# Output projection with the heads' scaling behind the products, a buffer for each block, and the last stage's first normalised rows made in it

## What was changed

In the projection, transposes now read the rows as loaded. A tile's product of each head goes to its own half of a PSUM bank, and VectorE multiplies each with the head's reciprocal root and adds it to the residual in place (the residual is loaded into y). Each of the 8 blocks has its own buffers for o, y, mean2 and rms; the loop over blocks is unrolled. After block 1's residual VectorE takes the moments of block 0's result, and after block 3's it writes its normalised rows to a buffer that stays resident (t.xn). The second mixture skips its own moments, root and normalisation of that block (`given`), and waits for the loaded rows at its residual. The other stages use the same resident buffer for tiles of their own. The core of the diff:

```diff
 class Prep:
-    def __init__(self, q, j, use, dense=None, sparse=None):
+    def __init__(self, q, j, use, dense=None, sparse=None, given=False):
         self.q, self.j, self.use, self.dense, self.sparse = q, j, use, dense, sparse
+        self.given = given
 def mixed_ffn(nc, t, new_sem, tag, pick_dram, consts_dram, down_dram, src, dst, xs, ys, zeroed, w_dram=None):
@@ -198,7 +199,7 @@
         mean_var = sb("mean_var", [P, TPB, 2])
         var_eps = sb("var_eps", [P, TPB])
         rstd = sb("rstd", [P, TPB])
-        xn = sb("xn", [P, TPB, D])
+        xn = t.xn
         xT = sb("xT", [P, KK, BLK])
         x_hi = sb("x_hi", [P, 2, KK, BLK], BF16)
         x_lo = sb("x_lo", [P, 2, KK, BLK], BF16)
@@ -363,7 +364,7 @@
         blocks = [Block(i % 2, i, FT * i, i // 2) for i in range(NB)]
         sparse_preps = [Prep(1 + i, 1, i, sparse=i) for i in range(NS_)]
-        dense_preps = [Prep(0, 0, 0, dense=blocks[0]), Prep(1 + NS_, 1, NS_, dense=blocks[1])]
+        dense_preps = [Prep(0, 0, 0, dense=blocks[0], given=not first), Prep(1 + NS_, 1, NS_, dense=blocks[1])]
         for i in range(2, NB):
             dense_preps.append(Prep(NS_ + i, i % 2, i // 2 + (NS_ if i % 2 else 0), dense=blocks[i]))
@@ -517,6 +518,9 @@
         @block.gpsimd
         def _(pool):
             def root(p):
+                if p.given:
+                    pool.sem_inc(rstd_ready, 1)
+                    return
                 pool.wait_ge(var_ready, p.q + 1)
                 nc.gpsimd.tensor_tensor(rstd[:, :], var_eps[:, :], t.minus_half[:, 0:TPB], ALU.pow)\
                     .then_inc(rstd_ready, 1)
@@ -995,6 +999,9 @@
             V = nc.vector
             def moments(p):
+                if p.given:
+                    dve.sem_inc(var_ready, 1)
+                    return
                 dve.wait_ge(x_loaded[p.j], 16 * (p.use + 1))
                 for tt in range(TPB):
                     own.done(V.bn_stats(stats[:, tt, :], x_in[:, p.j, tt, :]))
@@ -1006,6 +1013,9 @@
                 V.tensor_scalar(var_eps[:, :], mean_var[:, :, 1], EPS, None, ALU.add).then_inc(var_ready, 1)
             def normalize(p):
+                if p.given:
+                    dve.sem_inc(xn_ready, 1)
+                    return
                 dve.wait_ge(rstd_ready, p.q + 1)
                 if 2 <= p.q <= NS_ + 1:
                     dve.wait_ge(row_lo, p.q - 1)
@@ -1171,6 +1181,8 @@
                     V.tensor_tensor(lo, whole, hi, ALU.subtract).then_inc(w_cut, 1)
             def residual(b):
+                if dense_preps[b.blocks].given:
+                    dve.wait_ge(x_loaded[b.j], 16)
                 dve.wait_ge(down_done, b.tiles + (FT + 3))
                 for n in range(2):
                     mine = x_in[:, b.j, 2 * n:2 * n + 2, :]
@@ -1659,7 +1671,7 @@
         w, wT, w_norm = fast.w, fast.wT, fast.w_norm
         cols = sb("cols", [P, UNITS, QKV])
         rows = sb("rows", [P, UNITS, 2 * D + RATES])
-        o = sb("o", [P, UNITS, D])
+        o = t.xn
         arena = sb("arena", [P, UNITS, 5, 3 * BLK], BF16)
         small = sb("small", [P, UNITS, 4, 3 * HEADS])
         g_norm = sb("g_norm", [P, UNITS, 3 * HEADS], BF16)
@@ -2147,171 +2159,192 @@
 def project(nc, t, new_sem, o_in, x1, w_proj, o_weight, x2):
-    GROUP = 4
     with ExitStack() as ctx:
         def sb(name, shape, dt=F32):
             return ctx.enter_context(nc.sbuf_tensor(f"proj_{name}", shape, dt))
+        def pb(name):
+            return ctx.enter_context(nc.psum_tensor(f"proj_{name}", [P, BLK], F32))
+
         def sem(name):
             return new_sem(f"proj_{name}")
         w = sb("w", [P, KK, D])
         gain = sb("gain", [P, 1])
-        o = sb("o", [P, GROUP, TPB, D])
-        x_in = sb("x_in", [P, GROUP, TPB, D])
-        y = sb("y", [P, GROUP, TPB, D])
+        o = sb("o", [P, NBLK, TPB, D])
+        y = sb("y", [P, NBLK, TPB, D])
         square = sb("square", [P, 2, TPB, D])
-        mean2 = sb("mean2", [P, 2, TPB * KK])
-        rms = sb("rms", [P, 2, TPB * KK])
+        mean2 = sb("mean2", [P, NBLK, TPB * KK])
+        rms = sb("rms", [P, NBLK, TPB * KK])
         oT = sb("oT", [P, 2, KK, BLK])
-        turn = [[ctx.enter_context(nc.psum_tensor(f"proj_turn{j}{kk}", [P, BLK], F32)) for kk in range(KK)]
-                for j in range(2)]
-        out = [[ctx.enter_context(nc.psum_tensor(f"proj_out{j}{n}", [P, 2, D], F32)) for n in range(2)]
-               for j in range(2)]
+        stats = sb("stats", [P, TPB, 6])
+        mean_var = sb("mean_var", [P, TPB, 2])
+        var_eps = sb("var_eps", [P, TPB])
+        rstd = sb("rstd", [P, TPB])
+        pad = sb("pad", [P, 1])
+        turn = [[pb(f"turn{j}{kk}") for kk in range(KK)] for j in range(2)]
+        out = [pb(f"out{tt}") for tt in range(TPB)]
         w_in = sem("w_in")
...
+        o_loaded = [sem(f"o_loaded{b}") for b in range(NBLK)]
+        x_loaded = [sem(f"x_loaded{b}") for b in range(NBLK)]
...
         squared = sem("squared")
         mean2_done = sem("mean2_done")
         rms_done = sem("rms_done")
-        o_scaled = sem("o_scaled")
         turned = sem("turned")
         oT_done = sem("oT_done")
         out_ps = sem("out_ps")
...
         y_done = sem("y_done")
...
         dve_own = sem("dve_own")
         block = ctx.enter_context(nc.Block())
-        def over(eng, stages, steps=(), strides=()):
...
         @block.sync
         def _(sp):
...
+            def load_o(b):
+                sp.dma_start(o[:, b, :, :], o_in[b]).then_inc(o_loaded[b], 16)
+
+            def load_x(b):
+                sp.dma_start(y[:, b, :, :], x1[b].rearrange("p (t d) -> p t d", t=TPB)).then_inc(x_loaded[b], 16)
+
+            load_o(0)
             sp.dma_start(gain[:, :], o_weight).then_inc(w_in, 16)
...
             sp.dma_start(w[:, :, :], w_proj.rearrange("p (k n) -> p k n", k=KK)).then_inc(w_in, 16)
...
+            load_o(1)
+            for b in range(NBLK):
+                load_x(b)
+                if b + 2 < NBLK:
+                    load_o(b + 2)
+            for b in range(NBLK):
+                sp.wait_ge(y_done, b + 1)
+                sp.dma_start(x2[b].rearrange("p (t d) -> p t d", t=TPB), y[:, b, :, :]).then_inc(stored, 16)
+            sp.wait_ge(stored, 16 * NBLK)
         @block.gpsimd
         def _(pool):
...
+            def roots(b):
                 pool.wait_ge(mean2_done, b + 1)
...
+                nc.gpsimd.tensor_tensor(rms[:, b, :], mean2[:, b, :], t.minus_half[:, 0:TPB * KK], ALU.pow)\
                     .then_inc(rms_done, 1)
-            over(pool, [roots])
+
+            for b in range(3):
+                roots(b)
+            pool.wait_ge(var_ready, 1)
+            nc.gpsimd.tensor_tensor(rstd[:, :], var_eps[:, :], t.minus_half[:, 0:TPB], ALU.pow)\
+                .then_inc(rstd_ready, 1)
+            for b in range(3, NBLK):
+                roots(b)
         @block.scalar
         def _(act):
...
+            def squares(b):
+                act.wait_ge(o_loaded[b], 16)
+                if b >= 2:
+                    act.wait_ge(mean2_done, b - 1)
+                nc.scalar.activation(square[:, b % 2, :, :], o[:, b, :, :], ACT.Square).then_inc(squared, 1)
+
+            def gains(b):
+                if b == 0:
+                    act.wait_ge(w_in, 32)
+                if b >= 2:
+                    act.wait_ge(out_ps, (b - 1) * TPB)
                 for kk in range(KK):
...
-            over(act, [squares, gains])
+                    act.wait_ge(turned, b * KK + kk + 1)
+                    nc.scalar.activation(oT[:, b % 2, kk, :], turn[b % 2][kk][:, :], ACT.Copy,
+                                         scale=gain[:, 0:1]).then_inc(oT_done, 1)
+
+            for b in range(NBLK):
+                squares(b)
+                gains(b)
         @block.tensor
         def _(pe):
...
-                pe.wait_ge(o_scaled, b + 1)
+            def turns(b):
+                pe.wait_ge(o_loaded[b], 16)
                 for kk in range(KK):
+                    if b >= 2:
+                        pe.wait_ge(oT_done, (b - 2) * KK + kk + 1)
                     for tt in range(TPB):
...
+                        ins = nc.tensor.transpose(turn[b % 2][kk][:, tt * P:(tt + 1) * P],
+                                                  o[:, b, tt, kk * P:(kk + 1) * P], t.ident[:, :])
                     ins.then_inc(turned, 1)
...
+            def products(b):
+                if b == 0:
+                    pe.wait_ge(w_in, 32)
+                pe.wait_ge(oT_done, b * KK + KK)
                 for tt in range(TPB):
+                    if b >= 1:
+                        pe.wait_ge(out_read, (b - 1) * TPB + tt + 1)
                     for kk in range(KK):
-                        ins = nc.tensor.matmul(out[j % 2][tt // 2][:, tt % 2, :],
...
-                                               start=(kk == 0), stop=(kk == KK - 1))
...
-            over(pe, [turns, products])
```

(152 more changed lines are left out.)

## The computation

```python
def _L0_attn_ref(x, ...):
    ...
    (_, _, _), out = jax.lax.scan(step, (w0b, w1b, w2b), (qc, kc, vc, l0c, l1c, l2c))
    out = out.transpose(1, 0, 2, 3).reshape(bh, l, HEAD_DIM)          # HEAD_DIM = 128, two heads
    out = out * jax.lax.rsqrt(jnp.mean(out * out, axis=-1, keepdims=True) + 1e-05) * onorm_w
    out = out.reshape(b, H, l, HEAD_DIM).transpose(0, 2, 1, 3).reshape(b, l, d)
    return out @ W_proj

x = x + 0.5 * _L0_ffn_ref(_layernorm(x), ...)
x = x + _L0_attn_ref(_layernorm(x), ...)
x = x + 0.5 * _L0_ffn_ref(_layernorm(x), ...)
```

## The kernel as it stood

| what | value |
|---|---|
| time, median of 3 runs (lowest to highest) | 2313.24 us (2311.0 to 2313.93) |
| profiled execution: its own time, its span | 2313.72 us, 2311.8 us |
| busy over the span: TensorE, VectorE, ScalarE, GpSimd | 87%, 71%, 51%, 34% |
| granted TensorE clock, mean over the span | 0.964 |
| output projection, first load issued to last residual add | 1520.63 to 1604.8 us |
| first load of the last stage, its first transposes | 1608.42 us, 1616.78 us |

### One profiled run, no edit

How to read it: one execution, slowest core, us unless ns; L and a number is a source line. 1 busy time by engine, 2 the same in 40 slices (tenths; PEclk the granted TensorE clock), 3 DMA queues, 4 the chain that set the end, 5 groups by cost and what they waited for, 6 DMA issues and landing times. The chain is left out here.

```text
span 2311.8 us, 45080 instructions
## 1 busy us (share of the span) xinstructions
PE 2015.0 (87%) x15568; PEld 1338.3 (58%) x15568; DVE 1634.2 (71%) x3677; ACT 1182.4 (51%) x2232; POOL 796.4 (34%) x645
## 2 busy tenths in 40 slices
PE   6989998889996884889899899744899999889998
PEld 3646665556564553667777677533565665555655
DVE  6786676667874773788888888723567676666885
ACT  3543235553322674888888888721342334654322
POOL 3435750007641442233222332211231763003661
PEclk9999999999998996999999999967899999999999
DMA  4551118982214444111111110042020114994120
GB/s 173 197 181 59 57 41 185 213 189 58 62 37 160 164 155 156 35 45 41 41 43 47 46 41 24 13 143 104 19 65 27 40 50 92 215 213 125 54 65 25
DMA packets 249554, 213.82 MB, mean 92 GB/s; under 512 B 154252, under 2 KB 213204, under 8 KB 249392
## 3 DMA queue, kind: packets, MB, share of 16 engines
q1 hardware_dynamic: 226352, 173.82, 27.2%
q0 software_dynamic: 18432, 21.07, 3.2%
q10 hardware_dynamic: 4608, 16.78, 1.8%
HBM read 93.99 MB, written 113.34 MB: 90 GB/s over the span
## 5 line engine op out<-in xcount | busy, mean ns | idle before, releaser
L825 PE MATMUL ffn_gu<-ffn_x_hi,w_cut 128*128 128x512 bf16 x1920 | 615.2, 382 | 5.6 <-ACT ffn_sg L647 3.1
L647 ACT ACTIVATE ffn_sg<-ffn_gu 128x512 f32<-128x512 f32 x240 | 143.0, 596 | 538.6 <-PE ffn_gu L825 538.5
L1860 ACT ACTIVATE scan_arena<-scan_ps 128x512 bf16<-128x512 f32 (+4 forms) x640 | 329.5, 579 | 77.6 <-PE scan_ps L1930 49.9
L825 PE MATMUL ffn_gu<-ffn_x_lo,w_cut 128*128 128x512 bf16 x960 | 366.8, 382 | 0.0
L563 POOL DMA_INDIRECT ffn_arena<-ys,ffn_r_idx x192 | 205.9, 1072 | 459.6 <-DMA ys<-ffn_slot_temps 368.8
L863 PE MATMUL ffn_out<-w_cut,ffn_h_hi 128*128 128x256 bf16 x1920 | 327.4, 273 | 19.2 <-DVE ffn_h_lo L1164 18.6
L1149 DVE TENSOR_TENSOR ffn_su<-ffn_sg,ffn_gu 128x512 f32<-128x512 f32 x240 | 164.6, 686 | 216.8 <-PE ffn_gu L825 207.6
L825 PEld LDWEIGHTS ffn_gu<-ffn_x_hi,w_cut 128*128 128x128 bf16 x1920 | 190.4, 99 | 211.8 <-issue 11.0
L863 PE MATMUL ffn_out<-w_cut,ffn_h_lo 128*128 128x256 bf16 x960 | 261.6, 272 | 0.0
L1930 PE MATMUL scan_ps<-scan_arena 128*128 128x128 bf16 x2688 | 238.8, 220 | 13.5 <-ACT scan_arena L1860 9.5
L555 POOL DMA_INDIRECT xs<-ffn_arena,ffn_r_idx x192 | 197.8, 1030 | 128.4 <-issue 85.3
(11 more groups left out here) (255 smaller groups left out, 3831.2 us busy)
## 6 DMA issues: line engine op xcount, KB each, us to landing
ys<-ffn_slot_temps SPq DMA_DIRECT2D x128, 256.0 KB, 3.0
xs<-ffn_arena ACTq DMA_DIRECT2D x32, 512.0 KB, 2.8
cols<-qkv_cols SPq DMA_DIRECT2D x8, 1536.0 KB, 5.4
ffn_slot_temps<-ffn_w_dram SPq DMA_DIRECT2D x12, 768.0 KB, 4.6
rows<-qkv_rows SPq DMA_DIRECT2D x8, 1036.0 KB, 8.6
scan_rows<-rows SPq DMA_DIRECT2D x32, 259.0 KB, 2.9
scan_cols<-cols SPq DMA_DIRECT2D x32, 256.0 KB, 2.7
ffn_slot_temps<-down_s_dram SPq DMA_DIRECT2D x16, 384.0 KB, 3.5
```

Of the source, the lines that this page charges most:

```text
L647: nc.scalar.activation(sg[:, f % 2, :], g_ps[f % 2][:, :], ACT.Silu)\
L825: ins = nc.tensor.matmul(out[:, :], w(v, f, a, kk), xp[:, b.j, kk, :], start=(kk == 0 and n == 0), stop=(kk == KK - 1 and n == 2))
L1860: return nc.scalar.activation(out, in_, ACT.Copy, scale=scale)
```

## On the chip

New time over old: 0.9857, so faster.

| what | before | after |
|---|---|---|
| time, median (lowest to highest) | 2313.34 us (2311.0 to 2313.93), 4 runs | 2279.76 us (2278.7 to 2281.13), 4 runs |
| ratio, 95% interval | | 0.9857 (0.984 to 0.9874) |
| profiled execution: its own time, its span | 2313.72 us, 2311.8 us | 2278.9 us, 2277.1 us |
| ahead of the projection's first load | 1520.63 us | 1518.32 us |
| projection, first load issued to last add done | 84.15 us | 55.11 us |

The kernel is 33.6 us faster by the medians. Between the two spans (34.7 us) the projection gives 29.04 us, the start of the last stage 4.39; 2.31 come from the stages ahead, where the change does no more than place some tiles in a shared buffer, and 1.0 are given back behind.

The account below looks back on a forecast made before the run. The prediction took VectorE to bound the changed projection, at 5.1 to 5.3 us a block. Saving 29 us there and 7.5 us at the last stage's start, together 36 to 37, gave 2277 us, range 2268 to 2287.

Parts of the forecast that it names:

- VectorE becomes the limit: Output projection: VectorE needs 5.1 to 5.3 us a block, more than TensorE's 3.5 for products and 1.1 for transposes.
- the projection saves 29 us: Output projection: its end, last residual add included, moves to about 1575 to 1576 us, 29 us saved.
- the first block's products end at about 1537: Projection's opening at the halved clock: transposes of 1.97 us and products of about 7 end near 1537 us.
- eight scaled adds: Projection, VectorE: eight dependent operations of 256 columns at a pitch of 0.46 us take 3.7 us a block.
- the loads keep ahead: Projection's loads: at 380 GB/s, 8 MB need about 23 us and land ahead of their use.
- each block waits round a chain: Projection before: blocks run one after another, each waiting round mean, GpSimd root, scaling, transposes, products, sum; no engine full.
- the gain comes from taking root and scaling out of it: Projection: without root and scaling ahead, first transposes can start about 1524.5 us, where they started at 1530.43.
- the last stage starts its transposes 7.5 us sooner: Last stage's start: the path from load to transposes is gone; they start about 1609.3 where they started at 1616.78.
- moments and normalising cost 3.6 us in the projection: Projection: making the last stage's first rows there adds 3.6 us, less one mean.
- The way named for a slower outcome: Projection: clock stays halved, nothing overlaps, about 11.6 us a block; ends 18 us later, 2324 us in all; slower: chance 0.02.

## Looking back

### Why the prediction was right, and where it missed

The time was forecast at 2277 us (2268 to 2287) and came out at 2279.76, a saving of 33.6 us where 36 to 37 were forecast. Main cause of the outcome: the output projection shrank from 84.15 to 55.11 us, most of it because TensorE and VectorE no longer take turns. Before, VectorE's program order put the scaling of block 2 behind the sum of block 0, so that it started 7.4 us after its root was ready, and TensorE stood for that scaling. The kernel before with nothing but this order changed (each sum one place later) took 2295.44 us against 2311.66, and its projection 66.42 us: 17.7 of the 29.0 us. The other 11.3 us come from the exposed openings at blocks 0 and 4. At block 0 it is 7.8 us: 17.7 to the first products where the changed kernel needs 9.9. At block 4, 12.4 us passed between the last sum of one turn of four and the next products; by subtraction that part gave 3.5 us net, as the changed kernel's blocks are longer (5.25 us where the reordered one needs 4.1) and it has 3.9 us of extra work. These two parts were not tested one by one.

- That VectorE becomes the limit, at 5.1 to 5.3 us a block: right. A block took 5.25 us, with VectorE busy 92 to 94%.
- That the projection saves 29 us: right, 29.04, in part by luck. The forecast had the first block's products end at about 1537, which is 16.4 us after the first load. Its named terms, rows at 1524.5, 1.97 us of transposes and 7 of products, reach only 1533.5; 3.5 us go unnamed. In the trace the products began 4.0 us after the first transposes were done, as TensorE first waited for block 1's rows and transposed those, and took 4.9 us in place of 7; they ended 14.8 us after the first load and the first block's sums, which the forecast left out, at 15.9. These differences cancelled to half a microsecond. The terms behind it were right: eight scaled adds took 3.74 us (3.7 forecast).
- That the loads keep ahead: right but for the second block, whose rows TensorE waited for by 2.23 us ahead of the first products. 379 and 386 GB/s were moved from 1525 to 1545 us, and no sum waited for its rows.
- That each block waits round a chain, and that the gain comes from taking root and scaling out of it: in part. With all of the chain in place, and only the sums moved in VectorE's order, the kernel gave 17.7 of the 29.0 us, so there the order was the cost and not the chain. Of the other 11.3 us the chain has a share, as at the openings the first products do wait through it. But taking the scaling out is only one way of two to get the whole. With the scaling put back in front of the transposes, and done two blocks ahead of the sums, the kernel took 2281.06 us and the projection 55.71. With the scaling moved and the work left in turns of four it took 2280.05 us and 55.66. Each was enough to come within 0.6 us of the stage's 55.11; the order alone, in turns of four with the scaling in front, was not. The root was not in the repeating cycle at all: block 2's was ready 7.4 us before its scaling began.
- That the last stage starts its transposes 7.5 us sooner: the step that missed. It was 4.39 us. The forecast subtracted all of the work between the stage's load and its transposes, and did not ask what TensorE would wait for next: it also waits for a 192 KB table, whose load is queued behind 512 KB of rows. That wait had been hidden behind the normalisation. The trace puts 10.5 us of TensorE's idle time down to it, and with the wait moved behind the first expert products the transposes started 0.90 us after the first load in place of 4.08, and the kernel took 2277.52 us in place of 2279.87.
- That moments and normalising cost 3.6 us in the projection: 3.93, by the kernel that leaves them to the last stage. With only 4.1 us to win there, making the first rows early was worth nothing that can be measured: 2280.26 us without, 2279.76 and 2279.87 with. An estimate from these rows: with the table's wait moved, the early rows are worth about 3 us (0.9 us to the transposes in place of 8.1, less the 3.9 in the projection). No run left them out with the wait moved.

The way named for a slower outcome (the clock stays halved and nothing overlaps) did not come: the granted clock was 0.71 from 1525 to 1535 us and 1.00 after.

With the stages measured as they were, 29.0 + 4.4 = 33.4 us, beside 33.6 between the medians. That these two agree so well is partly luck: in the traces 2.3 us more were gained ahead of the projection and 1.0 lost behind it, and no step of the forecast has either.

### What to carry to other kernels

When two engines take turns, look in the order of the in-order engine for an operation whose inputs are long ready and that stands behind one that waits; moving one sum by one place gave 16.2 us here, about half of the 33.6 us of the whole change. Before counting a prologue as saved, list everything else that its first instruction waits for: the second-latest wait sets the gain. Work moved ahead into a stage whose limiting engine must do it gains only the difference between the two places, here nothing that can be measured.

### What was not expected of the hardware

The eight dependent operations of a block ran at two paces. Narrow windows of the timeline after give the first three starts:

```profile
1560.47 0.48 DVE L2313 SCALAR_TENSOR_TENSOR proj_y<-proj_out,proj_rms,proj_y 128x256 f32<-128x256 f32 x1
...
1560.99 0.88 DVE L2313 SCALAR_TENSOR_TENSOR proj_y<-proj_out,proj_rms,proj_y 128x256 f32<-128x256 f32 x2
...
1561.90 0.48 DVE L2313 SCALAR_TENSOR_TENSOR proj_y<-proj_out,proj_rms,proj_y 128x256 f32<-128x256 f32 x1
```

From a tile's first head to its second, which reads what the first wrote and waits for its semaphore, it is 0.52 us (1560.47 to 1560.99). From there to the next tile, with no such link, it is 0.40 (1560.99 + 0.88 - 0.48 = 1561.39). So such a link costs 0.12 us, four of them 0.5 us a block, in the stage's limiting engine; how much of it is the semaphore and how much the dependence was not separated. The Trainium skill, "VectorE: DVE Perf Modes", section "The DRAIN you can't avoid", measured copies where a semaphore behind each cost nothing extra; for these dependent operations the trace shows 0.12 us. Whether an order that does the first heads of all tiles first would win it back was not tried.

GpSimd's root of the same 8 columns took 1.64 us in all eight blocks after, and 2.54 us at the median before: in the five blocks where it started 0.17 us behind a scaling on VectorE. The three others took 1.64 us, and one of them did run beside a scaling, but had started first (1567.88 and 1567.95); that scaling took its usual 1.22 us. With the scaling put back in front of the transposes the six roots that started behind the start of one took 2.54 us again and the two others 1.64. So in these traces a root was slowed not by the overlap alone, but where the scaling had started first. The first line below is before, the second after; the sources view of either kernel shows it (duration ns min/median/max):

```profile
L2239 POOL TENSOR_TENSOR proj_rms<-proj_mean,minus_half x8: 1636/2541/2542, 1527.1 to 1585.6; 128x8 f32<-128x8 f32 x8
```

```profile
L2230 POOL TENSOR_TENSOR proj_rms<-proj_mean,minus_half x8: 1635/1635/1637, 1524.8 to 1565.9; 128x8 f32<-128x8 f32 x8
```

The Trainium skill, "GPSIMD Engine Reference", section "1. Specifications", says that GpSimd shares its SBUF interfaces with VectorE, with contention for VectorE instructions of two SBUF inputs. The trace agrees, with 2.54 us beside the scaling, which is such an instruction; the new sums take one tensor from PSUM, and the root beside them was not slowed. In the kernel before, no scaling waited for a slowed root.
